# Thirty-six stored expert units, all in high and low parts, in an eight-core attention and expert kernel

## The chip, the cores and the metric

One Trainium2 chip, all eight of its cores. Each core computes one eighth of the output and runs the same program. The time is device microseconds of the slowest core.

## The reference, cut to what matters

The input x is 4 batches of 128 channels, 32 steps and 256 positions. `_ln_c`, `_ln_t` normalise over channels and over the last axis of the tokens, `_bn` is a batch norm with given statistics.

```python
x = x + conv(_ln_c(x))          # attention over channels, gated
t = tokens(x)                   # (4, 8192, 128)
t = t + ffn(_ln_t(t))

def conv(x, Wq, bq, Wk, W1, W2):
    xm = mean over time of x;  q = xm @ Wq.T + bq;  k = xm @ Wk.T
    w = softmax(qh @ kh.T)      # 8 heads, 128 x 128 channels
    y = w @ v
    s = sigmoid(relu(mean(y) @ W1.T) @ W2.T)
    return y * s

def ffn(x, Wr, br, W1, ..., W2, ..., Wo, bo):       # 8 experts, width 128
    w = softmax(mean over the batches(x) @ Wr + br)
    h = relu(_bn(x @ W1[e] + b1[e]))
    h = relu(_bn(h @ W2[e] + b2[e]))
    return sum over e of w[:, e] * (h @ Wo[e] + bo[e])
```

The router's shares `w` are a mean over all four batches, so no expert's output can be weighed before batch 3 is through attention.

## The kernel before, in words

A core holds 32 of the 256 positions, which with 32 steps are 1024 tokens in each of 4 batches. The program has one instruction list for each engine. The order is written out by hand: `PLAN` (line 66) gives every step of every engine a place, `in_order` (line 175) sorts them, and each engine works its list strictly in that order. Semaphores order the engines among each other.

Attention (lines 747 to 844, and the steps of the same names on the other engines) runs batch by batch. Chunks of x come through a ring of four buffers (line 513); VectorE takes their statistics (`stats`, line 1029), GpSimd refines the root and makes a scaled picking matrix (`pick`, line 608), TensorE sums with it (`sum`, line 747). Then follow projections, scores, the softmax, the gate (`gate`, line 1106), the values, the residual sum `x1`, the token norm and its transposition into `xn_hi` and `xn_lo`.

The experts work in units: one batch, one expert and half of the tokens (512 columns) are a unit, so there are 64, sixteen for each batch, and `place(u)` gives batch, expert and half. A product of full precision is made of three fp32r matmuls: high by high, low weight by high, high by low. `layer1` (line 657) writes one of two PSUM banks, ScalarE takes the rectified high part (`relu1`, line 963), the low part comes from VectorE (`low1`, line 1183) or, for odd stored units, from GpSimd (`low1_pool`, line 632). `layer2` (line 674) has bank 2 alone for stored units, and banks 2 and 0 in turn after them (`bank2`, line 320).

The first 32 units (batches 0 and 1) are stored: `relu2` (line 975) writes the result of layer 2 into SBUF, because the router's shares aren't known yet. As the shares land in `w_buf`, GpSimd multiplies each stored unit by them (`weigh_stored`, line 637). Layer 3 of an even stored unit is parted: ScalarE makes a high part (`stored_high`, line 983), GpSimd the low part (`stored_low_even`, line 642), and TensorE three matmuls (lines 712 to 715). Of an odd one it is one plain fp32 matmul (line 708), which the chip runs as two instructions. The 32 units of batches 2 and 3 stay in PSUM: VectorE weighs them there (`weigh`, line 1187), ScalarE takes the high part (`high2`, line 988), VectorE the low part (`low2`, line 1194), TensorE the three matmuls of `layer3` (line 717). Each of the eight sums over experts (batch, half) gathers in a PSUM bank; `add_experts` (line 1202) adds it to `x1`, and SP stores it.

The router's shares go from TensorE through ScalarE to memory (line 551) and come back spread over all partitions by 16 loads into `w_buf` (line 557), expert by expert for the first half, then for the second. Behind the first of them SP loads the same rows as `route_T` (line 561). `bo_rows` (line 854) multiplies them by `bo` once, ScalarE copies the result into `bo_sum`, and GpSimd adds that to `x1` for all four batches (`add_bo`, line 647).

W1 and W2 are scaled on ScalarE (`scale_weights`, line 892), transposed on TensorE and split into parts. Ahead of the first unit TensorE multiplies zeros (`busy`, line 861) wherever it has nothing else to do.

## Time and profile before

| what | value |
| --- | --- |
| three runs | 249.22, 250.65, 250.62 us |
| median | 250.62 us |
| profiled execution | 250.88 us |
| its span, slowest core (7) | 249.1 us |
| spans of the eight cores | 244.5 to 249.1 us |
| busy on core 7: TensorE | 231.0 us, 93% |
| VectorE | 183.8 us, 74% |
| ScalarE | 150.0 us, 60% |
| GpSimd | 133.9 us, 54% |

The span is the time from a core's first to its last instruction; the execution's own time is 1.8 us longer. In the profile PE is TensorE's matmuls, PEld its weight loads, DVE VectorE, ACT ScalarE, POOL GpSimd and SPq the queue from which SP issues loads and stores. L708 is line 708 of the kernel. Matmuls overlap in the pipeline, so that the start of the next says more of their cost than the duration.

### The profile page before, as it was taken

The numbers are of one execution on the slowest core, as the hardware profiler recorded it, in microseconds if no ns is written. First come the engines' busy times: TensorE is split into PE (matmuls) and PEld (weight loads), VectorE is DVE, ScalarE is ACT, GpSimd is POOL, SyncE is SP. The second block draws the span as 40 slices with busy tenths as digits, with TensorE's granted clock in tenths as the row PEclk, the third lists the DMA queues.
The fourth block names the chain that finished last, engine by engine and source line by source line (L and its number), as shares of the span: only waits on it lengthen the run. The fifth ranks groups of instructions, "written<-read, shape, count | busy, mean of one in ns | idle before, by whom it ended". The sixth has DMA issues, their size and how long they took to land.

```text
span 249.1 us, 4869 instructions; the slowest of 8 cores (244.5 to 249.1 us)
## 1 busy us (share of the span) xinstructions
PE 231.0 (93%) x1613; PEld 173.7 (70%) x1613; DVE 183.8 (74%) x493; ACT 150.0 (60%) x372; POOL 133.9 (54%) x187
## 2 busy tenths in 40 slices
PE   8489999999999979999867989999999999999994
PEld 8378878766867666788535665677777667777862
DVE  0596699997999999974677445557899258599882
ACT  2013896687786888878957686625456244474540
POOL 3147103467536483554063224897999999992020
PEclk9859999999999999999999799799999999999999
DMA  6999997408848446002000008980100020101002
GB/s 178 272 305 314 351 328 239 176 3 266 261 151 288 142 186 234 0 3 84 4 1 1 0 9 128 298 252 3 73 13 0 1 87 0 42 1 42 3 0 84
DMA packets 8048, 30.02 MB, mean 121 GB/s; under 512 B 1032, under 2 KB 1104, under 8 KB 6104
## 3 DMA queue, kind: packets, MB, share of 16 engines
q1 hardware_dynamic: 8024, 29.72, 37.9%
q8 instruction: 13, 0.21, 0.3%
q14 instruction: 11, 0.09, 0.1%
HBM read 27.58 MB, written 2.13 MB: 119 GB/s over the span
## 4 chain that ended last, share of the span: by engine, by line
PE 69%; DVE 8%; ACT 8%; DMA 7%; issue 3%; POOL 2%; SPq 2%; DVEq 0%; ACTq 0%; POOLq 0%
DMA w_T_sb<-w_T 7%; PE ps L690 6%; PE ps L693 6%; PE ps L669 6%; PE ps L708 6%; PE ps L691 5%; PE ps L672 5%; PE ps L670 5%; PE ps L760 4%; PE ps L731 3%; PE ps L728 3%; PE ps L729 3%; PE ps L815 3%; PE ps L773 2%; DVE h_lo L1185 2%
## 5 line engine op out<-in xcount | busy, mean ns | idle before, releaser
L1040 DVE BATCH_NORM_STATS2 bn<-ring 128x6 f32<-128x256 f32 x128 | 45.1, 411 | 10.7 <-DMA ring<-x_pos 10.6
L641 POOL TENSOR_TENSOR h<-h,w_buf 128x512 f32<-128x512 f32 x32 | 40.7, 1297 | 3.9 <-DMA w_buf<-route_rows 3.9
L635 POOL TENSOR_TENSOR h_lo<-h_raw,h_hi 128x512 fp32r<-128x512 f32 x16 | 20.7, 1294 | 38.3 <-ACT h_hi L972 38.3
L1185 DVE SCALAR_TENSOR_TENSOR h_lo<-ps,h_hi 128x512 fp32r<-128x512 f32 x48 | 32.4, 684 | 8.9 <-ACT h_hi L974 8.9
L974 ACT ACTIVATE h_hi<-ps 128x512 fp32r<-128x512 f32 x48 | 28.0, 595 | 15.1 <-PE ps L672 9.7
L992 ACT ACTIVATE h_hi<-ps 128x512 fp32r<-128x512 f32 x32 | 19.2, 599 | 26.3 <-DVE ps L1192 24.5
L1192 DVE SCALAR_TENSOR_TENSOR ps<-ps,prm,w_buf 128x512 f32<-128x512 f32 x32 | 23.6, 758 | 12.3 <-PE ps L693 11.9
L690 PE MATMUL ps<-h_hi,w_hi 128*128 128x512 f32 x64 | 29.3, 458 | 0.7 <-ACT h L982 0.2
L645 POOL TENSOR_TENSOR stored_lo<-h,stored_hi 128x512 fp32r<-128x512 f32 x16 | 20.7, 1298 | 15.8 <-ACT stored_hi L987 15.6
L669 PE MATMUL ps<-xn_hi,w_hi 128*128 128x512 f32 x64 | 28.1, 439 | 0.8 <-DVE h_lo L1185 0.6
L693 PE MATMUL ps<-h_lo,w_hi 128*128 128x512 f32 x64 | 26.7, 417 | 0.9 <-DVE h_lo L1185 0.9
L982 ACT ACTIVATE h<-ps,prm 128x512 f32<-128x512 f32 x32 | 21.9, 683 | 9.0 <-PE ps L693 8.6
L864 PE MATMUL ps<-zeros 128*128 128x128 f32 x170 | 25.2, 302 | 1.0 <-POOL zeros L595 1.0
L691 PE MATMUL ps<-h_hi,w_lo 128*128 128x512 f32 x64 | 25.6, 400 | 0.0
L672 PE MATMUL ps<-xn_lo,w_hi 128*128 128x512 f32 x64 | 25.5, 399 | 0.0
L670 PE MATMUL ps<-xn_hi,w_lo 128*128 128x512 f32 x64 | 25.3, 396 | 0.0
L864 PEld LDWEIGHTS ps<-zeros 128*128 128x128 f32 x170 | 22.8, 212 | 3.0 <-issue 1.9
L1199 DVE SCALAR_TENSOR_TENSOR h_lo<-ps,h_hi 128x512 fp32r<-128x512 f32 x32 | 21.8, 688 | 2.3 <-ACT h_hi L992 2.2
L760 PE MATMUL ps<-ring,pick 128*32 128x128 f32 x512 | 18.2, 287 | 5.7 <-POOL pick L617 5.7
L760 PEld LDWEIGHTS ps<-ring,pick 128*32 128x32 f32 x512 | 14.2, 111 | 9.2 <-POOL pick L617 6.7
L499 POOL TENSOR_TENSOR newton<-var,guess 128x16 f32<-128x16 f32 (+1 forms) x16 | 3.5, 220 | 28.7 <-ACT guess L879 28.5
L669 PEld LDWEIGHTS ps<-xn_hi,w_hi 128*128 128x128 f32 x64 | 12.1, 189 | 8.3 <-DVE h_lo L1185 3.1
(145 smaller groups left out, 479.6 us busy)
## 6 DMA issues: line engine op xcount, KB each, us to landing
ring<-x_pos SPq DMA_DIRECT2D x15, 1024.0 KB, 7.1
w_buf<-route_rows SPq DMA_DIRECT2D x16, 256.0 KB, 8.6
x<-x_chan SPq DMA_DIRECT2D x4, 512.0 KB, 11.4
x_own<-x_own_in SPq DMA_DIRECT2D x4, 512.0 KB, 12.1
out<-x SPq DMA_DIRECT2D x8, 256.0 KB, 2.1
ring<-x_pos SPq DMA_DIRECT2D x2, 512.0 KB, 13.9
w_T_sb<-w_T SPq DMA_DIRECT2D x2, 512.0 KB, 15.4
wqk_sb<-wqk_T SPq DMA_DIRECT2D x1, 512.0 KB, 16.9
```

The costliest lines, as they stand in the source:

```text
L641: pool.tensor_tensor(h2[b][:], h2[b][:], w_buf[:, e, columns(j)], ALU.mult).then_inc(stored_weighed, 1)
L669: pe.matmul(z, w_hi[W1][:, e], xn_hi[b][:, columns(j)], start=True, stop=False)
L670: pe.matmul(z, w_lo[W1][:, e], xn_hi[b][:, columns(j)], start=False, stop=False)
L672: pe.matmul(z, w_hi[W1][:, e], xn_lo[b][:, columns(j)], start=False, stop=True).then_inc(z1_full, 1)
L690: pe.matmul(z, w_hi[W2][:, e], h1_hi[:, u % 2], start=True, stop=False)
L691: pe.matmul(z, w_lo[W2][:, e], h1_hi[:, u % 2], start=False, stop=False)
L693: pe.matmul(z, w_hi[W2][:, e], h1_lo[:, u % 2], start=False, stop=True).then_inc(z2_full, 1)
L760: mm = pe.matmul(ws_ps[quad:quad + HD, h // 4], pick[:, b % 2, h, j], chunk_view(k)[:, h, :, j], start=(q == 0 and j == 0 and h < 4), stop ...
L864: pe.matmul(ps[:, 2, 0:P], zeros[:], zeros[:], start=True, stop=True)
L974: act.activation(h1_hi[:, b % 2], z, ACT.Relu).then_inc(h1_hi_ready, 1)
L1040: op = dve.bn_stats(bn6[:, n % 2, h], chunk_view(k)[:, h].rearrange("p c j -> p (c j)"))
L1185: dve.scalar_tensor_tensor(h1_lo[:, b % 2], ps[:, bank1(b)], 0.0, h1_hi[:, b % 2].bitcast(F32), ALU.max, ALU.subtract).then_inc(h1_lo_read ...
```

## The change

It does seven things.

1. 36 units are stored instead of 32: the first four of batch 2 as well. They come first in the order of weighing (`STORED`).
2. All stored units are parted in layer 3 (`WHOLE = 0`). ScalarE makes 36 high parts, with three buffers instead of two; the low parts of the even places stay on GpSimd, those of the odd places are a new step on VectorE (`stored_low_odd`).
3. Layer 2 uses banks 2 and 0 in turn from unit 22 on instead of 32. For that the logits of batch 3 move from bank 0 to bank 3.
4. The term of bo becomes one fp32r matmul of 72 rows in each of the eight sums (`add_bias`), ahead of the sum's last unit. Its rows hold high, low and high parts of bo against high, high and low parts of the shares, so bo and the shares are loaded three times each; two small steps on ScalarE and two on VectorE make the parts. `bo_rows`, `bo_copy` and `add_bo` go.
5. W2 is scaled by GpSimd (`scale_second`) in two pieces, each one product of 128x512.
6. Both pieces of chunk 3, not only the second, have their Newton step and pick on VectorE; of batch 0's keys three instead of two are copied there.
7. The orders of all engines are new. Ahead of the first group of layer 3 stand 42 units of layer 1 and 38 of layer 2 (before: 38 and 36); between batch 3's scores and the router's transposition stand 21 groups of layers 1 and 2 (before: 13). Batch 3's copy of Wo on ScalarE (`high_wo`) comes after the gate's exponential instead of ahead of it, and `low_wo` on GpSimd follows it as before; the layer-2 group between `se1` and `se2` of batch 3 is gone.

```diff
-STORE = 32
+STORE = 36
-STORED_SLOTS = 2
+STORED_SLOTS = 3
+WHOLE = 0
+SECOND_BANK = 22
+BO_ROWS = 2 * HD + E
+HIGH_LOW, LOW_HIGH = slice(HD, HD + E), slice(2 * HD, 2 * HD + E)
-ON_VECTOR = PIECES_OF[CPB - 1] - 1
+ON_VECTOR = (PIECES_OF[CPB - 1] - 2, PIECES_OF[CPB - 1] - 1)
+STORED = tuple(range(2 * UPB, STORE)) + tuple(range(2 * UPB))
...
         def bank2(u):
-            return 2 if u < STORE or u % 2 == 0 else 0
+            return 2 if u < SECOND_BANK or u % 2 == 0 else 0
...
-            bank = tok_ps[:, 0] if b < B - 1 else ps[:, 0]
+            bank = tok_ps[:, 0] if b < B - 1 else att_ps[:, 0]
...
                         if e == 0 and j == 0:
-                            sp.wait_ge(attn_ready, B)
-                            sp.dma_start(route_T[:], route_rows[:]).then_inc(route_T_loaded, 16)
+                            for rows in (slice(0, E), HIGH_LOW, LOW_HIGH):
+                                sp.dma_start(route_raw[rows], route_rows[:]).then_inc(route_T_loaded, 16)
...
+                    if s == "scale_second":
+                        pool.wait_ge(prm_ready, 1)
+                        pool.wait_ge(w_T_loaded[W2], 16)
+                        es = slice(b * E // 2, (b + 1) * E // 2)
+                        pool.tensor_tensor(w_T[W2][:, es], w_T[W2][:, es], scale_all[:, NORM2][:, es].unsqueeze(2).to_broadcast(
+                            [P, E // 2, P]), ALU.mult).then_inc(w2_scaled, 1)
...
-                    if s == "add_bo":
...
+                def add_bias(b, j):
+                    pe.wait_ge(bo_ready, 1)
+                    pe.wait_ge(route_T_ready, 1)
+                    pe.matmul(acc(b, j), bo[:], route_T[:, columns(j)], start=False, stop=False)
...
                     elif u:
-                        pe.wait_ge(logits_added, B)
+                        pe.wait_ge(xm_ready, B)
...
-                    if a % 2:
-                        pe.wait_ge(stored_weighed, a + 1)
-                        pe.matmul(z, wo_raw[:, e], h2[a][:], start=(e == 0), stop=(e == E - 1)).then_inc(stored_added, 1)
+                    last = closing[b, j] == ("layer3_stored", n)
+                    if last:
+                        add_bias(b, j)
+                    if whole(n):
+                        pe.wait_ge(stored_weighed, n + 1)
+                        pe.matmul(z, wo_raw[:, e], h2[a][:], start=(e == 0), stop=last).then_inc(stored_added, 1)
                     else:
...
+                        if a % 2:
+                            pe.wait_ge(stored_lo_odd, (n - WHOLE) // 2 + 1)
+                        else:
+                            pe.wait_ge(stored_lo_even, n // 2 + 1)
+                        pe.matmul(z, wo_hi[:, e], stored_lo[a][:], start=False, stop=last).then_inc(stored_added, 1)
...
+                    if s == "stored_low_odd":
+                        n = 2 * b + 1
+                        dve.wait_ge(stored_hi_ready, parted(n))
+                        dve.tensor_tensor(stored_lo[STORED[n]][:], h2[STORED[n]][:], stored_hi[:, (parted(n) - 1) % STORED_SLOTS].bitcast(F32),
+                                          ALU.subtract).then_inc(stored_lo_odd, 1)
```

## Rows read from the trace of the kernel before

**Rows 1.** Busy time of each engine in four stretches, core 7.
```profile
core 7: us, PE busy (x) PEld busy (x) DVE busy (x) ACT busy (x) POOL busy (x), PEclk, DMA share, GB/s
48.00:118.00 70.00, 67.23 (x677) 50.95 (x675) 62.15 (x210) 55.48 (x147) 39.13 (x76) 1.00 0.43 143
118.00:140.00 22.00, 17.71 (x104) 11.34 (x105) 14.58 (x50) 16.02 (x44) 7.95 (x8) 0.94 0.01 6
140.00:160.00 20.00, 18.94 (x70) 12.22 (x69) 9.98 (x21) 14.88 (x29) 8.26 (x6) 0.93 0.49 101
160.00:246.00 86.00, 85.82 (x340) 62.83 (x339) 63.37 (x96) 40.52 (x72) 64.02 (x49) 0.99 0.14 45
```

**Rows 2.** TensorE in order of time (start us, us, engine, line, what).
```profile
155.13 1.98 PE L860 MATMUL ps<-route_T,bo_sb 8*128 8x512 f32 x4
...
160.54 0.63 PE L728 MATMUL ps<-h_hi,wo_hi 128*128 128x512 f32 x1
...
172.35 0.39 PE L712 MATMUL ps<-stored_hi,wo_hi 128*128 128x512 f32 x1
...
173.04 1.02 PE L708 MATMUL ps<-h,wo_raw 128*128 128x512 f32 x2
...
174.13 0.40 PE L729 MATMUL ps<-h_hi,wo_lo 128*128 128x512 f32 x1
...
245.43 0.39 PE L731 MATMUL ps<-h_lo,wo_hi 128*128 128x512 f32 x1
```

**Rows 3.** SP's queue in order of time, around the loads of w_buf.
```profile
146.78 0.36 SPq L557 DMA_DIRECT2D w_buf<-route_rows  x1
147.19 0.45 SPq L561 DMA_DIRECT2D route_T<-route_rows  x1
...
148.58 1.19 SPq L557 DMA_DIRECT2D w_buf<-route_rows  x2
```

**Rows 4.** The tile w_buf: from the issue of a load to its landing.
```profile
DMA to landing us min/median/max: 6.8/8.6/9.5
```

**Rows 5.** GpSimd in order of time, its first weighings.
```profile
153.62 2.52 POOL L641 TENSOR_TENSOR h<-h,w_buf 128x512 f32<-128x512 f32 x2 [3.15 <-DMA w_buf<-route_rows]
```

**Rows 6.** All engines in order of time, in two short stretches.
```profile
95.84 1.05 POOL L617 TENSOR_TENSOR pick<-rstd,table_sb 128x512 f32<-128x512 f32 x1
...
96.25 0.72 DVE L1167 TENSOR_TENSOR logits<-logits,logits_b 128x64 f32<-128x64 f32 x1
...
127.74 2.38 POOL L631 TENSOR_TENSOR wo_lo<-wo_raw,wo_hi 128x1024 fp32r<-128x1024 f32 x1 [1.74 <-ACT wo_hi L908]
...
128.14 2.06 DVE L1112 TENSOR_SCALAR attn<-attn,gate 128x128 f32<-128x128 f32 x1
...
130.07 1.30 POOL L635 TENSOR_TENSOR h_lo<-h_raw,h_hi 128x512 fp32r<-128x512 f32 x1
```

**Rows 7.** Two lines of VectorE over the whole span: shortest, median and longest.
```profile
L1167 DVE TENSOR_TENSOR logits<-logits,logits_b x3: 224/225/722, 96.2 to 141.1; 128x64 f32<-128x64 f32 x3
...
L1112 DVE TENSOR_SCALAR attn<-attn,gate x4: 287/302/2059, 37.8 to 128.1; 128x128 f32<-128x128 f32 x4
```

**Rows 8.** Groups by line (count | busy us, mean ns | idle before).
```profile
L974 ACT ACTIVATE h_hi<-ps 128x512 fp32r<-128x512 f32 x48 | 28.0, 595 | 15.1 <-PE ps L672 9.7 <-PE ps L693 5.2
L982 ACT ACTIVATE h<-ps,prm 128x512 f32<-128x512 f32 x32 | 21.9, 683 | 9.0 <-PE ps L693 8.6
...
L645 POOL TENSOR_TENSOR stored_lo<-h,stored_hi 128x512 fp32r<-128x512 f32 x16 | 20.7, 1298 | 15.8 <-ACT stored_hi L987 15.6
...
L987 ACT ACTIVATE stored_hi<-h 128x512 fp32r<-128x512 f32 x16 | 10.1, 630 | 3.0 <-POOL h L641 1.4 <-PE ps L715 1.2
L653 POOL TENSOR_TENSOR x<-x,bo_sum 128x1024 f32<-128x1024 f32 x4 | 9.6, 2402 | 0.0
```

**Rows 9.** GpSimd in order of time, the pause after the parameters.
```profile
37.86 0.22 POOL L499 TENSOR_TENSOR newton<-var,guess 128x16 f32<-128x16 f32 x1 [10.42 <-ACT guess L879]
```

**Rows 10.** VectorE in order of time, two low parts and two weighings.
```profile
162.99 1.28 DVE L1185 SCALAR_TENSOR_TENSOR h_lo<-ps,h_hi 128x512 fp32r<-128x512 f32 x2
...
166.76 1.45 DVE L1192 SCALAR_TENSOR_TENSOR ps<-ps,prm,w_buf 128x512 f32<-128x512 f32 x2 [2.49 <-PE ps L693]
```

More of the change, by code:

```diff
@@ L270, in build_program @@
         s_p.close()
-        xn_hi, xn_lo = ([early] + late for early, late in zip(xn_early, xn_late))
+        xn_hi, xn_lo = ([early, second] + late for early, second, late in zip(xn_early, xn_second, xn_late))
         s_l, sb = scope()
@@ L359, in wait_low, with whole, parted, k_first @@
                 eng.wait_ge(signal, n)
+        def whole(n):
+            return n < WHOLE and n % 2 == 1
+        def parted(n):
+            return sum(1 for v in range(n + 1) if not whole(v))
         def columns(j):
             return slice(j * BANK, (j + 1) * BANK)
+        def k_first(b):
+            return HG // 2 if b else HG - 1
         def weights_bank(n, j):
```

343 lines of the change are left out of this document (187 added, 156 removed), and 31 rows, old and new, of the table PLAN.

## The prediction

> **What bounds the kernel now.** I read the stretches first, then the order of TensorE's matmuls, then what each engine does around the loads of the router's weights. The stretches [rows 1] show three regimes. From 48 to 118 us VectorE is busy 62.2 of 70 us (statistics, attention) and TensorE fills in between. From 118 to 160 us, while batch 3 goes through attention and the router, nobody is full: TensorE stands idle for 4.3 us of the first 22 and 1.1 us of the next 20, and its clock averages 0.94 and 0.93, which is time lost too. From 160 us on TensorE is busy 85.8 of 86 us; GpSimd 64.0, VectorE 63.4, ScalarE 40.5.
>
> In that last stretch the start of one matmul to the next tells the price [rows 2]. A group of three parted matmuls (172.35 to 173.04) takes 0.69 us, 0.23 us each; the durations printed (0.39) overlap. A whole unit starts at 173.04, and the second matmul of the next group at 174.13; less one of 0.23 that leaves 0.86 us. So the plain product of an odd stored unit is dearer for TensorE than its three parted ones. Layer 3 begins at 160.54; the last group ends 0.4 us after 245.43, at about 245.85, and the span at 249.1: 3.2 us for the last sum and its store. In between stand 26 groups of layer 1, 28 of layer 2, 48 of layer 3 (102 x 0.69 = 70.4) and 16 whole units (13.8): 84.2 of 85.3 us. This end is TensorE's own work; 1.1 us are gaps.
>
> The sum below is made against the profiled execution (250.88 us: span 249.1 and 1.8 around it), which lies 0.26 us above the median of 250.62.
>
> **The change part by part.**
>
> Matmuls. 16 whole units become groups: 16 x (0.86 - 0.69) = -2.7 us. The bias in rows took 1.98 us in four pieces [rows 2]; now 8 matmuls of 0.23 give 1.8, so this is even. In the new order 42 groups of layer 1 and 38 of layer 2 stand ahead of the first of layer 3 (before: 38 and 36). Behind it remain 22 + 26 + 64 = 112 groups, 77.3 us, with the bias 79.1, and with the old gaps 80.2, against 85.3.
>
> When layer 3 can begin. The first load of w_buf is issued at 146.78, the fifth at about 149.3 [rows 3] and they need 6.8 to 9.5 us [rows 4]; the first weighing starts at 153.62 [rows 5]. The first unstored unit is now number 36, expert 4, so VectorE waits for the fifth load: about 149.3 + 9.3 = 158.6, 5.0 us behind the first. Two more small loads stand in SP's queue ahead of it (0.45 us for one [rows 3]): 5.9 us. With VectorE's 0.95 us beyond the place of that unit in TensorE's order, layer 3 starts 6.85 us after the first weighing.
>
> The first weighing hangs on batch 3. There the gate's product on VectorE ran 2.06 us at 128.14 [rows 6] where the same line otherwise needs 0.29 to 0.30 [rows 7]: it ended as GpSimd's subtraction of Wo (127.74 + 2.38 = 130.12) ended. In the new order Wo's copy comes after the gate's exponential, so this subtraction starts behind the product: -1.76 us; and the layer-2 group between the gate's two products goes away, -0.69. Against that, 21 groups instead of 13 now stand between batch 3's scores and the router. Eight more give ScalarE four layer-1 copies (0.60, odd units two [rows 8]), 3.6 us, and four of layer 2 (0.68), 2.7 us, and ScalarE was busy 16.0 of 22 us there [rows 1]: 22.3, full. Its queue is in order, so the chain's copies can stand behind these. Ends: -2.4 and +2.0 us. I take -1.5, nearer to the rows that are on the chain: first weighing at 152.1, layer 3 at 158.95.
>
> Is TensorE ready by then? It needs 6 groups more than at 160.54 (4.1 us), and no rows of the bias (-2.0): 162.6 less what it recovers of the 5.4 us idle and of the slow clock (6 and 7% of 22 and 20 us, 2.7) [rows 1]. Layer 2 had a single bank until unit 32, each unit waiting for the copy of the one before; two banks from unit 23 remove that wait (TensorE's new wait there is for batch 3's sums, which end well before the unit that needs it). I take half, 4.1 us, so 158.5: in time. If nothing is recovered, layer 3 starts 3.7 us late.
>
> GpSimd. It loses four sums of 2.40 us [rows 8] (9.6) and gains four weighings and two low parts of 1.26 to 1.30 (7.7). Up to the low part of the 25th stored unit it has 26 weighings and 13 low parts, 39 x 1.265 [rows 5] = 49.3; from 152.1, and 0.9 later for the two small loads, this is 202.3. TensorE wants it 66 groups after 158.95, at 204.4. The margin is 2.1 us. Scaling W2 at the start (two pieces, 1.3 us each by the weighing) falls where it waited 10.4 us [rows 9]: nothing, and ScalarE loses eight instructions. If W2 landed late, GpSimd would hold up one pick.
>
> The odd low parts. 18 subtractions of 128x512 with both inputs in SBUF go to VectorE, which the kernel before does not have. Alone I take 0.64 us, as two of the same size took 1.28 [rows 10]. But GpSimd is at work nearly all the time here, and two rows show VectorE held by it: the sum of the logits, both inputs in SBUF, took 0.72 us at 96.25 and ended 0.08 us after the pick on GpSimd (95.84 + 1.05 = 96.89) [rows 6], with 0.22 otherwise [rows 7]. The ends are no wait and one whole GpSimd operation, 1.30. A VectorE instruction arriving at any moment of it waits half: 0.65, so 1.29 each. VectorE's tail is then 24 low parts of layer 1 and 28 of layer 3 at 0.64 (33.3), 28 weighings at 0.72 (20.2 [rows 10]), 8 sums at 0.64 (5.1): 58.6, and 18 x 1.29 = 23.2, in all 81.8. It has from 158.0 to 239.15, 81.15 us: over by 0.7.
>
> The other way round, GpSimd's next operation may wait for VectorE's. In the one row that could show it, GpSimd went on at 130.07 with its usual 1.30 [rows 6], so nothing for a short one; the other end is VectorE's whole 0.64. I take 0.3: 12 odd ones until the 25th unit, 3.6 us, less the margin of 2.1: 1.5 us late. With 0.64 it is 5.6. The two delays lie side by side, so I count the larger, 1.5.
>
> The Trainium skill says the same as these rows and more: in SBUF — State Buffer, section "Who interferes with whom", a VectorE instruction with two SBUF inputs contends with a GpSimd instruction that reads SBUF, and whichever issues second blocks fully. By that rule GpSimd would pay the whole 0.64, and the sum below would be 4.1 us higher; the one row on GpSimd's side is too short to decide.
>
> Cheap edits. Each ScalarE high part takes 0.63 [rows 8]; 20 more are 12.6 us, four fewer of layer 3 give back 2.4, in a stretch where ScalarE idles 45 of 86 us. Clearing two more buffers and the second Newton step on VectorE fall before the first layer-1 group, where loads are awaited. The parts of bo and the router rows are small, and used only as a sum closes.
>
> Sum: 158.95 + 80.2 + 1.5 + 3.2 = 243.85; with 1.8 around it 245.65, less 0.26 for the median: **245.4 us**, 2.1% below before.
>
> **The rivals.**
> *VectorE's odd parts cost no wait:* 243.9; with the full gain on the chain, 243.0. For it: the order could send them into GpSimd's gaps. Against: GpSimd has hardly any gaps after 170 us.
> *ScalarE delays batch 3's chain:* the first weighing at 155.6 instead of 152.1, +3.5: 248.9, within 1%, which is about what a measurement of this kernel can tell from no change. For it: the 22.3 of 22 us. Against: much of that work can be done earlier, since the start loses W2's scaling.
> *GpSimd pays as much as VectorE:* behind every odd part its next operation waits the whole 0.64, 5.6 us late at the 25th unit: 249.5. For it: it has no gap in which to hide; against: 130.07 [rows 6]. This is the skill's rule of the shared port.
> *VectorE becomes the bound of the tail:* each odd part waits for a whole GpSimd operation, 1.94 each, 34.9 us, 93.5 in all: 12.4 us more than it has, 256.3. It ends slower than before from 1.63 us each (6.7 us over), by 1% from 1.76. For it: both engines are full, so requests meet always; against: an even mix of arrivals gives half.
> *The second bank recovers nothing:* layer 3 at 162.6, +3.7, which gives GpSimd its margin, so not 1.5 on top: 247.5.
>
> **How the numbers follow.** Forecast 0.33, no wait 0.20, ScalarE 0.14, GpSimd pays 0.14, no recovery 0.05, VectorE the bound 0.10, 0.04 for others. Range 241 to 253: below it the chain and the wait both go well and the clock stays up, above it lies most of the VectorE case. Faster than 248.1: 0.29 of the first, 0.20, and 0.11 of the third to fifth, whose terms may be smaller: 0.60. Slower than 253.1: the VectorE case, and 0.07 where the third and fourth meet: 0.17. The rest 0.23.
>
> **What would show it.** Right: groups of 0.69 us through the tail without whole units; the first weighing near 152; odd subtractions between 0.6 and 1.9 us, with ends at the ends of GpSimd operations; short gaps of TensorE waiting for GpSimd's low parts about 190 to 205 us. Wrong: a gate product that is still 2 us, a first weighing after 154, VectorE over 95% busy in the tail with TensorE waiting for it, or odd parts that all take 0.64.

## The result, and the profile after the change

The changed kernel is slightly slower: 251.8 us median of 20 runs, against 250.3 us for the kernel before over the 20 runs it shared the chip with. The ratio is 1.0056 with an interval of 1.0036 to 1.0076. Forecast was 245.4 us, so the sign was wrong. Ratios here and below leave disturbed executions out. Where an experiment's time is given in us, it is its ratio times 250.3. The profiled execution took 250.63 us (span 248.8, core 7), the quickest of the 20.

The four stretches, to be held against [rows 1]:

```profile
48.00:118.00 70.00, 67.43 (x685) 50.73 (x685) 63.37 (x216) 54.88 (x150) 39.53 (x76) 1.00 0.44 151
118.00:140.00 22.00, 21.21 (x130) 15.09 (x127) 14.04 (x53) 19.82 (x51) 7.81 (x6) 1.00 0.01 2
140.00:160.00 20.00, 15.98 (x60) 10.13 (x60) 9.41 (x17) 15.14 (x30) 8.28 (x10) 0.91 0.51 73
160.00:246.00 86.00, 82.92 (x347) 63.43 (x346) 78.54 (x106) 48.87 (x87) 72.08 (x52) 1.00 0.22 52
```

The columns are TensorE's matmuls and weight loads, VectorE, ScalarE, GpSimd, clock, DMA. From 118 to 140 us TensorE is now busy 21.2 of 22 us at full clock (before: 17.7 at 0.94). It loses that again from 140 to 160 us: 4.0 us idle and a clock of 0.91. In the last stretch it idles 3 us, where it idled 0.2.

Where the second loss lies, TensorE in order of time (the third figure of a row is the duration, the bracket the idle time before it and who ended it):

```profile
153.49 0.40 PE L709 MATMUL ps<-xn_lo,w_hi 128*128 128x512 f32 x1
156.69 0.79 PE L727 MATMUL ps<-h_hi,w_hi 128*128 128x512 f32 x1 [2.80 <-ACT h L1034]
...
160.62 0.39 PE L756 MATMUL ps<-stored_hi,wo_hi 128*128 128x512 f32 x1
...
161.08 0.39 PE L762 MATMUL ps<-stored_lo,wo_hi 128*128 128x512 f32 x1
163.29 0.47 PE L780 MATMUL ps<-h_hi,wo_hi 128*128 128x512 f32 x1 [1.82 <-ACT h_hi L1046]
...
172.72 0.40 PE L756 MATMUL ps<-stored_hi,wo_hi 128*128 128x512 f32 x1
...
173.42 0.40 PE L780 MATMUL ps<-h_hi,wo_hi 128*128 128x512 f32 x1
...
245.21 0.39 PE L783 MATMUL ps<-h_lo,wo_hi 128*128 128x512 f32 x1
```

One group of layer 3 runs at 160.62. The first unstored unit, number 36, starts at 163.29; before, the first unstored unit started at 160.54 [rows 2]. From there on an odd stored unit takes 0.70 us (172.72 to 173.42). The last matmul starts at 245.21 and ends at 245.60.

What it waited for, seen on ScalarE, VectorE and GpSimd:

```profile
154.53 1.06 ACT L1058 ACTIVATE route_T<-route_raw 72x1024 fp32r<-72x1024 f32 x1 [2.48 <-DMA route_raw<-route_rows]
...
155.62 1.76 DVE L1239 TENSOR_TENSOR route_T<-route_raw,route_T 8x1024 fp32r<-8x1024 f32 x1 [2.75 <-ACT route_T L1058]
...
161.76 1.44 DVE L1261 SCALAR_TENSOR_TENSOR ps<-ps,prm,w_buf 128x512 f32<-128x512 f32 x2 [2.00 <-DMA w_buf<-route_rows]
...
153.43 1.27 POOL L680 TENSOR_TENSOR h<-h,w_buf 128x512 f32<-128x512 f32 x1 [2.63 <-DMA w_buf<-route_rows]
...
159.63 1.29 POOL L684 TENSOR_TENSOR stored_lo<-h,stored_hi 128x512 fp32r<-128x512 f32 x1 [3.34 <-ACT stored_hi L1041]
```

Two things stand in the way at once. ScalarE's copy of the router rows for the bias, in order in its queue, waits for its small loads; behind it wait the unit copies for which TensorE idles from 153.9 to 156.7. And VectorE's first weighing waits for the fifth load of w_buf until 161.76. GpSimd's first weighing, at 153.43, is where it was [rows 5]. The other cores are not all like core 7. On cores 0, 1, 3, 5 and 6 TensorE's waits ahead of the first group of layer 3 are at most 1.0 us each, and it then waits 2.4 to 4.2 us in front of unit 36: there the fifth load is nearly the whole loss.

### The profile page after: what moved, and what is told of

Read it like the earlier page. It is cut to its first block, busy times and chain, and to the rows that moved or that the text cites. A ratio compares the mean times of both kernels' runs of the same rounds, so it can differ in the third digit from the quotient of the medians.

```text
span 248.8 us, 4954 instructions; the slowest of 8 cores (244.3 to 248.8 us)
## 1 busy us (share of the span) xinstructions
PE 227.6 (91%) x1629; PEld 175.4 (70%) x1629; DVE 198.0 (80%) x508; ACT 157.7 (63%) x385; POOL 143.7 (58%) x190
## 4 chain that ended last, share of the span: by engine, by line
PE 41%; DMA 16%; POOL 15%; DVE 10%; issue 9%; ACT 5%; SPq 1%; DVEq 0%; POOLq 0%; ACTq 0%
DMA ring<-x_pos 13%; POOL h L680 12%; PE ps L727 4%; PE ps L818 4%; PE ps L706 4%; DVE bn L1095 4%; PE ps L730 3%; PE ps L728 3%; PE ps L709 3%; PE ps L707 3%; DVE x_pos L1179 3%; DMA w_buf<-route_rows 2%; POOL stored_lo L684 2%; PE ps L831 2%; PE ps L762 2%
## 5 line engine op out<-in xcount | busy, mean ns | idle before, releaser
L680 POOL TENSOR_TENSOR h<-h,w_buf 128x512 f32<-128x512 f32 x36 | 51.1, 1440 | 3.0 <-DMA w_buf<-route_rows 3.0
L1249 DVE SCALAR_TENSOR_TENSOR h_lo<-ps,h_hi 128x512 fp32r<-128x512 f32 x46 | 31.3, 681 | 9.7 <-ACT h_hi L1024 9.6
L673 POOL TENSOR_TENSOR h_lo<-h_raw,h_hi 128x512 fp32r<-128x512 f32 x18 | 23.4, 1299 | 25.9 <-ACT h_hi L1022 25.7
L1024 ACT ACTIVATE h_hi<-ps 128x512 fp32r<-128x512 f32 x46 | 27.3, 596 | 14.8 <-PE ps L730 12.1
L1041 ACT ACTIVATE stored_hi<-h 128x512 fp32r<-128x512 f32 x36 | 22.1, 631 | 11.9 <-POOL h L680 5.9
L684 POOL TENSOR_TENSOR stored_lo<-h,stored_hi 128x512 fp32r<-128x512 f32 x18 | 24.8, 1380 | 7.1 <-ACT stored_hi L1041 7.1
L1034 ACT ACTIVATE h<-ps,prm 128x512 f32<-128x512 f32 x36 | 24.4, 687 | 6.0 <-PE ps L730 5.5
L1261 DVE SCALAR_TENSOR_TENSOR ps<-ps,prm,w_buf 128x512 f32<-128x512 f32 x28 | 20.5, 755 | 5.4 <-PE ps L730 3.1
L1254 DVE TENSOR_TENSOR stored_lo<-h,stored_hi 128x512 fp32r<-128x512 f32 x18 | 23.2, 1296 | 0.6 <-ACT stored_hi L1041 0.5
L1046 ACT ACTIVATE h_hi<-ps 128x512 fp32r<-128x512 f32 x28 | 16.5, 599 | 11.3 <-DVE ps L1261 10.3
L527 POOL TENSOR_TENSOR newton<-var,guess 128x16 f32<-128x16 f32 x15 | 3.4, 225 | 30.5 <-ACT guess L930 30.4
```

The costliest lines, as they stand in the source:

```text
L680: pool.tensor_tensor(h2[a][:], h2[a][:], w_buf[:, e, columns(j)], ALU.mult).then_inc(stored_weighed, 1)
L684: pool.tensor_tensor(stored_lo[STORED[n]][:], h2[STORED[n]][:], stored_hi[:, (parted(n) - 1) % STORED_SLOTS].bitcast(F32), ALU.subtract).t ...
L1249: dve.scalar_tensor_tensor(h1_lo[:, b % 2], ps[:, bank1(b)], 0.0, h1_hi[:, b % 2].bitcast(F32), ALU.max, ALU.subtract).then_inc(h1_lo_read ...
```

## The experiments

Three theories went in. A: the bias' steps hold their queues. B, widened to C: layer 2's two banks are filled by units 36 and 37, which can't leave before loads five and six land, so TensorE runs dry; and A stands beside it. D: batch 3's chain is longer than before. The forecast's odd parts and second bank were tried as well.

**1 to 4: one wait at a time.**

```diff
e1  -    "route_low": (173,),        "route_high": (152,),
    +    "route_low": (193.5,),      "route_high": (171.5,),
e2  -                    for e in range(E):
    +                    for e in (0, 4, 1, 5, 2, 3, 6, 7) if j == 0 else range(E):
e3  both, and the three loads of route_raw behind the last load of w_buf
e4  (kernel before)
    -            return 2 if u < STORE or u % 2 == 0 else 0
    +            return 2 if u < 22 or u % 2 == 0 else 0
    -            bank = tok_ps[:, 0] if b < B - 1 else ps[:, 0]
    +            bank = tok_ps[:, 0] if b < B - 1 else att_ps[:, 0]
```

> The changed kernel with one thing moved: ScalarE's copy of the router rows and VectorE's subtraction behind it go down their queues, to just before the bias is first used. Theory A (these two steps, which I had costed at nothing, hold their engines in order while the small loads land): ScalarE idles 2.5 us less at 152 us, VectorE 2.8 us less at 153, the first matmul of layer 3 (160.62) comes at about 157.5 and the time falls by about 3 us, from 251.8 to 248.8. Theory B (the fifth load of w_buf, which unit 36 needs, sets the start of layer 3): the idle time moves but VectorE's first weighing stays at 161.8 and the group of unit 36 at 163.3; the time stays within 0.7 us of 251.8. If A is only half, the units' work in front of layer 3 is done earlier and TensorE simply waits longer for unit 36.

> The changed kernel with one thing moved: among the first eight loads of w_buf, expert 4 (which the first unstored unit needs) is issued second, then 1, 5, 2, 3, 6, 7. Theory B: VectorE's first weighing comes 1.5 to 4 us earlier than 161.8; as ScalarE's copies of the high parts are still behind the router rows, the group of unit 36 starts at about 161.3 instead of 163.3 and the time falls by about 2 us, to 250. Theory A: the first weighing is earlier, but the first matmul of layer 3 stays at 160.6 and the time within 0.7 us of 251.8. GpSimd's second weighing may come 0.6 us later.

> Both moves together, and the three small loads of the router rows behind all sixteen of w_buf. If A and B each hold the start of layer 3 (the later of two waits, so that neither alone is worth much), the first matmul of layer 3 comes at about 157 and the group of unit 36 at about 158, 5 us before the changed kernel's, and GpSimd's first low part at 156.5 instead of 159.6; the time falls by 3 to 5 us, to 247 to 249, below the kernel before. If the changed kernel's loss lies in the tail instead (odd low parts against GpSimd), the earlier start is given back there and the time falls by less than 1.5 us.

> The kernel before with the second bank for layer 2 from unit 23 and nothing else of the change (batch 3's logits move to another bank for it). My forecast's step: TensorE recovers half of what it loses between 118 and 160 us, so its idle time there (5.4 us) falls by 2 us or more; the first weighing at 153.6 sets the start of layer 3 all the same, so the time falls by no more than 1 us, to 249.3 to 250.3. Rival (in this order the single bank is not what TensorE waits for): idle time and time unchanged within 0.4 us.

Measured: e1 1.0224 (1.0175 to 1.0274), e2 1.0028 (0.9996 to 1.0060), e3 1.0270 (1.0191 to 1.0348), e4 1.0004 (0.9974 to 1.0034). No theory had expected e1 to be 4 us slower than the changed kernel. Its profile (core 4, the slowest) shows why, TensorE and VectorE first, then TensorE's clock:

```profile
157.37 0.39 PE L762 MATMUL ps<-stored_lo,wo_hi 128*128 128x512 f32 x1
162.94 0.77 PE L780 MATMUL ps<-h_hi,wo_hi 128*128 128x512 f32 x1 [5.17 <-ACT h_hi L1046]
...
176.18 0.61 PE L692 MATMUL ps<-route_T,bo_parts 72*128 72x512 f32 x1 [3.27 <-DVE route_T L1239]
...
161.40 1.42 DVE L1261 SCALAR_TENSOR_TENSOR ps<-ps,prm,w_buf 128x512 f32<-128x512 f32 x2 [5.35 <-DMA w_buf<-route_rows]
```

```profile
157.00:163.00 6.00, 0.83 (x5) 0.38 (x3) 1.59 (x3) 0.74 (x2) 2.66 (x3) 0.98 1.00 161
163.00:167.00 4.00, 4.00 (x11) 3.13 (x12) 3.79 (x5) 2.03 (x5) 2.96 (x3) 0.61 0.94 225
```

TensorE is at layer 3 by 156.9 (after the change 159.0 on this core, 160.6 on core 7), and then waits 5.2 us for unit 36, whose load lands no sooner. That is B. The rest is of my making: the bias, now placed too late, waits 3.3 us, and after each wait TensorE runs at the lower clock for a while (granted clock 0.61 on average from 163 to 167 us, groups of 1.28 us). So e1 spoils its own answer on A. e3 has the same late bias (TensorE waits 4.7 us for it on the slowest core) and says as little. e2 alone gains 0.3% on the changed kernel, and the two intervals overlap. In e4 the second bank alone gives nothing: TensorE is busy 17.4 of the 22 us from 118 on, as in [rows 1].

**5 to 8: the first unstored unit takes the first load; odd parts tried in three forms.** In e5 the four additional stored units are the last of batch 2, not the first.

```diff
e5  -STORED = tuple(range(2 * UPB, STORE)) + tuple(range(2 * UPB))
    +STORED = tuple(range(E)) + tuple(range(2 * UPB, STORE)) + tuple(range(E, 2 * UPB))
     def place(u):
    +            if 2 * UPB <= u < 3 * UPB:
    +                u = 2 * UPB + (u - STORE) % UPB
     ... (second half's loads begin with expert 4; sums opened and closed by the first and last group in TensorE's order)
e6  = e5 with route_low at 186.5, route_high at 165.5, route_raw loaded behind the first eight of w_buf
e7  = e6 with
    -dve.tensor_tensor(stored_lo[...], h2[...], stored_hi[...], ALU.subtract)
    +dve.tensor_scalar(stored_lo[...], h2[...], 2.0 ** -13, None, ALU.mult)
e8  = e6 with WHOLE = STORE (no odd high and low parts)
```

> The changed kernel with the four additional stored units taken from the end of batch 2 (second half, experts 4 to 7) instead of its start, so that the first unstored unit needs expert 0, the first load of w_buf, as in the kernel before; GpSimd starts with batch 0; the loads of the second half begin with expert 4. The work and the order of every engine's steps are the same. Theory C (the two banks of layer 2 are filled by the first two unstored units, which stay there until loads five and six land, so TensorE runs dry; the router rows' copy holds ScalarE beside it, and the later of the two counts): the fifth load is gone, but the copy still holds the units before, so the group of the first unstored unit starts at about 160.8 instead of 163.3 and the time falls by 1 to 2.5 us, to 249.3 to 250.8. Rival (the loss is in the tail): no change within 0.5 us of 251.8.

> The same, and the router rows for the bias are loaded behind the first eight loads of w_buf, copied by ScalarE and subtracted by VectorE about twelve steps later in their queues (earlier than in the run where the bias then waited 4.1 us for them). Theory C: both waits are gone, the group of the first unstored unit starts at 156.5 to 158 (5 us before the changed kernel's 163.3), and the time falls by 4 to 5 us, to 247 to 248, below the kernel before (ratio 0.99). Rival: GpSimd, which starts no earlier than its first load, becomes late in the tail and takes back more than half: 249 to 250.

> The run before this one in the list (first load, router rows late) with VectorE's odd low parts replaced by a scaling of the same tile (one SBUF input instead of two, same shape and output): this leaves out the subtraction of the high part. Theory: two SBUF inputs are what meets GpSimd. Then an odd part takes 0.6 to 0.7 us instead of 1.3, GpSimd's weighings return from 1.44 to 1.30 us, VectorE and GpSimd end 11 and 6 us less busy, and the time is 1 to 2.5 us below that of the run with both moves. Rival (the tail's small gaps have another cause, or GpSimd's slack hides them): busy times fall but the time stays within 0.5 us.

> The run with both moves, with the 18 odd stored units multiplied whole as in the kernel before: no odd low parts on VectorE, 18 fewer high parts on ScalarE. By my forecast's term each whole unit costs TensorE 0.17 us more, 18 of them 3.1 us; what VectorE and GpSimd lose to each other in the tail (gaps of some 2 us) is given back, so the time is 1 to 2 us above that of the run with both moves. If the odd parts cost nothing on the path, it is 3 us above; if they cost as much as they save, the same within 0.5 us.

Measured: e5 1.0002 (0.9964 to 1.0040), e6 0.9968 (0.9936 to 1.0000), e7 0.9880 (0.9829 to 0.9930), e8 0.9923 (0.9889 to 0.9957). e5 came as C expects: 1.4 us better than the changed kernel (the two intervals just overlap), level with before. e6 brings layer 3 forward as expected; here TensorE, VectorE and ScalarE of its slowest core:

```profile
156.00 0.39 PE L758 MATMUL ps<-stored_hi,wo_hi 128*128 128x512 f32 x1
...
156.70 0.39 PE L780 MATMUL ps<-h_hi,wo_hi 128*128 128x512 f32 x1
...
167.67 0.50 PE L764 MATMUL ps<-stored_lo,wo_hi 128*128 128x512 f32 x1 [1.40 <-DVE stored_lo L1255]
...
155.06 1.41 DVE L1262 SCALAR_TENSOR_TENSOR ps<-ps,prm,w_buf 128x512 f32<-128x512 f32 x2
...
163.62 1.06 ACT L1059 ACTIVATE route_T<-route_raw 72x1024 fp32r<-72x1024 f32 x1 [2.24 <-DMA route_raw<-route_rows]
```

At the start of layer 3 nothing waits for a load, and the first unstored unit starts 5.3 us sooner than after the change (medians over the cores, 161.4 and 156.1). But the time falls by 2.2 us, not 4 to 5: most is given back in the tail, as the rival of e6 said. In that profile TensorE's groups behind the first unstored unit exceed 0.69 us each by 5.6 to 8.0 us in all on the eight cores, against 3.0 to 4.6 in the changed kernel. The rival's cause, GpSimd, is not the only one. The second wait was moved and not removed: the router rows are now loaded late, and ScalarE's copy of them (163.62) waits for them on seven of the eight cores, up to 2.24 us. On core 7 some 5 of the 8.0 us lie within 10 us behind that copy, the wait at 167.67 among them. e7, e8, e14 and e18 carry the same wait, up to 2.9, 4.5, 3.3 and 4.2 us of it. It is plainest in e8, which has no odd parts: core 2, without the wait, loses 0.7 us in its tail, core 7, with 4.45 us of it, 6.9 us, and its span is 247.8 us against 240.7 to 244.8 on the others. A version with e6's places and early loads of the router rows was not run. e8 points to the odd parts as well: with them gone the kernel is not slower but 0.45% faster (intervals overlapping), though by my term each whole unit costs TensorE 0.17 us more. e7, which leaves out the subtraction, is 0.9% faster than e6, but its parts still took 1044 ns on average, not the 600 to 700 expected.

**9 to 12: the chain of batch 3, and fewer odd parts.**

```diff
e9   = e6 with
     "key_rows": -(..., 198)  +(..., 195.5)     "exp":    -(..., 112)  +(..., 108.5)
     "se_exp":   -(..., 118)  +(..., 115.5)     "attn_T_copy": -(..., 121)  +(..., 118.5)
     "route_copy": -(140,)    +(138.5,)
e10  = e8 with the same five;  e12 = the changed kernel with the same five
e11  = e10 with WHOLE = 24: the last 6 odd units parted
```

> The run with both moves (first load, router rows late) with the chain of batch 3 put ahead of the units' copies: on ScalarE the second half of the exponentials directly behind the first, the gate's exponential ahead of two copies, the copy of the transposed attention ahead of Wo's and a unit's copy, the copy of the router rows ahead of the last normalisation; on TensorE the key rows ahead of two groups. By the medians over cores, from the last centring to the first load of w_buf takes 31.9 us before the change and 35.5 after it. Theory D (the new order put two layer-1 copies and one of layer 2 between the halves of the exponentials, +2.5 us, and Wo's copy ahead of the attention's, +0.9): that stretch returns to 32.5 to 33.3 us, the first weighing comes 2 to 3 us earlier. If the chain then sets the end, the time falls by 1.5 to 2.5 us to 247; if TensorE's own work up to layer 3 is the later one by now, or GpSimd in the tail, by less than 0.7.

> The same with the odd stored units whole (no odd low parts on VectorE). Without them the tail has no wait for VectorE and few for GpSimd, so an earlier start is kept: 1 to 2 us below the run with odd units whole and the old chain (248.2), so 246.2 to 247.2, and below the run with the chain alone.

> The same chain, with the first 12 odd stored units whole and the last 6 parted: those 6 stand where GpSimd is about to run out of work. If the odd parts harm through GpSimd's lateness, the last 6 cost nothing and save 6 x 0.17 = 1 us against all odd whole; if they harm by VectorE's own time, the two runs are alike within 0.5 us.

> The changed kernel with the chain's order alone. Theory D with C: the chain comes 2 to 3 us earlier, the first load and with it the fifth too, the group of unit 36 starts at about 160.8 instead of 163.3 (slowest core) and the time falls by 1.5 to 2.5 us to 249.3 to 250.3, level with the kernel before. If the start of layer 3 is held by TensorE's order and the router rows' copy, the time falls by less than 0.7 us.

Measured: e9 1.0169 (1.0126 to 1.0212), e10 1.0093 (1.0061 to 1.0125), e11 1.0058 (1.0028 to 1.0089), e12 1.0217 (1.0173 to 1.0260). Theory D as I had it fell: each is 4 us or more slower than its counterpart. The chain had become longer, not shorter. The table gives, from the instructions of all eight cores of a profile, the median time of a step after the start of batch 3's centring (for e12, e14, e17 and the two kernels):

```
                                     before  after   e12    e14    e17
key rows start on TensorE              9.8   12.3   11.2   12.3   11.2
second half of exponentials ends      10.4   13.8   11.5   13.8   11.5
gate's exponential starts             15.0   17.5   18.5   17.5   17.5
gate's last product ends              17.7   18.4   19.4   18.4   20.4
transposed attention copied           18.4   19.9   21.4   19.9   22.5
router's shift ends                   28.1   31.4   35.6   31.4   34.0
first load of w_buf issued            31.9   35.5   39.6   35.5   38.1
centring starts, us of the span      112.0  110.3  110.1  110.1  111.1
```

In e12 the exponentials end 2.3 us sooner, as meant. But three queues are in order, and the copies of units that I put behind the chain's steps on ScalarE stand ahead of its next step on TensorE. e12, core 5, ScalarE and TensorE:

```profile
129.82 0.17 ACT L985 ACTIVATE se_exp<-ps 128x1 f32<-128x1 f32 x1 [1.22 <-PE ps L862]
129.89 1.26 ACT L1034 ACTIVATE h<-ps,prm 128x512 f32<-128x512 f32 x2
132.62 0.28 ACT L989 ACTIVATE attn_T<-ps 128x128 f32<-128x128 f32 x1 [1.47 <-PE ps L865]
...
130.62 0.50 PE L727 MATMUL ps<-h_hi,w_hi 128*128 128x512 f32 x1 [0.84 <-ACT h L1034]
...
132.17 0.41 PE L865 MATMUL ps<-table_sb,attn 128*128 128x128 f32 x1
...
134.56 0.80 PE L706 MATMUL ps<-xn_hi,w_hi 128*128 128x512 f32 x1 [0.70 <-ACT h_raw L1020]
```

The gate's exponential waits 1.22 us for its matmul in front of two copies, for which in turn TensorE waits before it can transpose the attention; then ScalarE waits 1.47 us for that.

What these runs do show is what the chain is worth. The first load, in us of the span (medians over cores), came 5.4 us later in e9 than in e6, 4.5 later in e10 than in e8, 4.3 later in e12 than after the change; the times rose by 5.0, 4.3 and 4.0 us. With the last six odd units parted (e11 and e17 below, against e14) it is 4.8 and 2.9 us later and 5.4 and 4.2 us slower. By the intervals each of these differences of time is good to about 1.3 us, so a microsecond of chain costs about a microsecond of time.

**13 to 16: four questions that were left.**

```diff
e13  = e8 with "key_rows" at 195.5, "exp" at 108.5, "layer1" of unit 24 at 195.7, its "low1" at 152.5
e14  = e6 with WHOLE = 24 (12 odd units whole, the last 6 parted)
e15  = the changed kernel with route_low at 186.5 and route_high at 165.5
e16  = the changed kernel with WHOLE = STORE
```

> The run with both moves and odd units whole, with one place of batch 3's chain made shorter in all queues at once: the second half of the exponentials directly behind the first on ScalarE, unit 24's layer 1 behind the key rows on TensorE, its low part between the two sums of the gate on VectorE (in the runs with the chain moved it stayed ahead of them and held VectorE). Theory D, mended (the chain is late because layer-1 and layer-2 work of units stands inside it in the three in-order queues; moving it in one queue only moves the wait): from the last centring to the first load of w_buf 35.5 us becomes 33 to 34, and as the runs with the chain moved show that lateness goes nearly whole into the time (4.5 to 5.4 us of it cost 3.8 to 4.9), the time falls by 1 to 2 us, to 246.2 to 247.2 from 248.2. If it is again no shorter, the wait is in another place of the chain.

> The run with both moves, the first 12 odd stored units whole, the last 6 parted. If the odd parts harm because VectorE and GpSimd block each other while GpSimd is the later one, the last 6 save 6 x 0.17 = 1.0 us against all odd whole: 247.2. If they save nothing (as 0.3 us with the moved chain suggests), 248 to 248.3.

> The changed kernel with the router rows' copy and subtraction moved to the middle place alone (before the second odd part, so that the bias does not wait as it did with the late place); loads as in the changed kernel. Theory C: TensorE comes to layer 3 four us earlier, finds the two banks full until the fifth load, and the group of unit 36 starts where it did (161 to 163 on the late cores): the time stays within 0.7 us of 251.8. If the copy alone were the loss, 248.

> The changed kernel with its 18 odd stored units whole, nothing else. By my forecast's two terms (0.17 us each on TensorE, 3.1; 1.5 of GpSimd's lateness given back) the time would rise by 1.6 us to 253.4. With the start late as it is, the gaps of the tail are 3.6 to 3.9 us, of which the odd parts' share goes: if that share is the 1.1 us by which odd whole was better than parted with both moves, plus the 3.1, the time falls to 250.7.

Measured: e13 0.9962 (0.9913 to 1.0012), e14 0.9844 (0.9811 to 0.9876), e15 1.0097 (1.0064 to 1.0130), e16 1.0023 (0.9992 to 1.0055). e13 is not shorter: the first load is issued 37.5 us after the centring (e8: 35.5), since VectorE waits for unit 24's low part between the gate's sums. e14 is the best version: 246.4 us, 1.6% below the kernel before, and 0.8% below all odd whole (the 6 x 0.17 us of TensorE would be 0.4%; the rest is not explained). e15: the bias' steps alone, out of the way, bring nothing; the time is rather above the changed kernel's. e16: with odd units whole the changed kernel comes to 250.9, as the lower of its two expectations (250.7) said, not the 253.4 of my forecast's terms; the intervals of the two kernels still overlap.

**17 and 18: the chain once more, and what in the odd part meets GpSimd.**

```diff
e17  = e14 with "key_rows" at 195.5, "exp" at 108.5, unit 24's "layer1" at 195.7 and "low1" at 154.5,
       "se1" at 199.5, "se2" at 200.5, "se_exp" at 114.5
e18  = e6 with
    -dve.tensor_tensor(stored_lo[...], h2[...], stored_hi[...], ALU.subtract)
    +dve.tensor_scalar(stored_lo[...], h2[...], 2.0 ** -13, 0.0, ALU.mult, ALU.add, accum_out=odd_sum[:, b:b + 1])
```

> The run with the last six odd units parted, and the chain of batch 3 shortened in all three queues: second half of the exponentials directly behind the first; unit 24's layer 1 behind the key rows, and its low part behind both sums of the gate and the gate's input; the gate's two small matmuls ahead of units 26 and 24, its exponential ahead of unit 26's copy. Theory D, mended (what made the last attempt longer was unit 24's low part, waited for between the two sums of the gate): the gate's exponential comes 1 to 2 us earlier than 17.5 us after the centring, the first load at 33.5 to 34.5 us instead of 35.5, and the time falls by 0.8 to 1.5 us, to 245 to 245.7 from 246.5. If the stretch stays at 35 or above, the chain's length in this order is not to be had by such moves, and its cause stays open.

> The run with both moves and the odd low parts replaced by a scaling of the same tile, now in the form that also writes its sum (a scratch column; the subtraction is left out as in the run with one input, where the scalings still took 417 to 1559 ns, 1044 on average, and GpSimd's weighings 1347). If it is the second of VectorE's paths to SBUF that meets GpSimd, and the plain scaling takes it too for speed, this form takes an even 0.65 to 0.75 us, GpSimd's weighings fall to 1285 as with odd units whole, and the time is level with the one-input run (247.0) or up to 1 us below. If any reading of SBUF by VectorE meets GpSimd, the parts stay uneven between 0.65 and 1.8 us. The Trainium skill says the first: in SBUF — State Buffer, section Who interferes with whom, a VectorE instruction with one SBUF input outside the modes that use both ports does not contend, and scalings may enter such a mode, but not the form that writes its accumulator; no row here shows which mode an instruction ran in.

Measured: e17 1.0012 (0.9978 to 1.0046), e18 0.9851 (0.9802 to 0.9899). In e17 the gate's input is 1.0 us sooner, and the gate's product 2.0 us later: now VectorE waits for unit 26's low part. Three attempts at shortening the chain each moved its wait to another queue. That units' work inside the chain delays it fits all of them, but a version without that delay was not made, so this stays argued.

e18, which like e7 leaves out the subtraction, came as expected. The 18 odd parts (shortest, median, longest) in the changed kernel, in e7 and in e18:

```profile
L1254 DVE TENSOR_TENSOR stored_lo<-h,stored_hi x18: 683/1261/1842, 164.5 to 240.7; 128x512 fp32r<-128x512 f32 x18
```

```profile
L1255 DVE TENSOR_SCALAR stored_lo<-h x18: 417/1034/1559, 158.7 to 238.5; 128x512 fp32r<-128x512 f32 x18
```

```profile
L1256 DVE TENSOR_SCALAR_CACHE_REDUCE stored_lo<-h x18: 673/678/687, 157.0 to 237.5; 128x512 fp32r<-128x512 f32 x18
```

The same tile, read by the same engine beside the same GpSimd work: two inputs wait up to 1.16 us beyond the shortest, one input in the plain form up to 1.14, one input in the form with the sum never. The Trainium skill says this in SBUF — State Buffer, section "Who interferes with whom": one SBUF input outside the modes with two ports does not contend, and a scaling can enter such a mode except in the form that writes its accumulator. The rows agree; which mode an instruction ran in, no row shows. Reading the sum is one more instruction of 0.08 us each. The time is 1.2% (2.9 us, by the intervals good to 1.5) below e6: about that is what the meeting of the odd parts with GpSimd costs once layer 3 starts early.

## Why the prediction was wrong

The step that failed is the start of layer 3: 158.95 us in the forecast, 163.29 in the profile for the unit meant. Three of its terms were wrong: the chain of batch 3 (-1.5 us), the fifth load of w_buf (5.9 us behind the first weighing) and the bias' steps (put at nothing). Behind it the odd parts cost more than their term, which about cancels what they save.

The sum went from 158.95 us for the start of layer 3 to 243.85 us for the span; the profile has 248.8. The 4.95 us between them, term by term on the same core: first weighing 153.43 instead of 152.1, +1.3; from there to VectorE's weighing of unit 36 8.3 us instead of 5.9, +2.4; from that to its group 1.5 instead of 0.95, +0.6; one stored group done before, -0.7; gaps in the tail 3.9 instead of 2.6 (from 163.29 to 245.60 is 82.3 us, less 111 groups and the bias, 78.4), +1.3; the end 3.2 as forecast. Together 4.9. The start of layer 3 carried most of it. This execution lies 1.2 us below the kernel's median of 251.8; what the others lose beyond it no trace shows.

**The chain of batch 3 (forecast -1.5 us): wrong in sign.** The mechanism I put first did come true, the gate's product is free of GpSimd's subtraction:

```profile
129.68 0.29 DVE L1168 TENSOR_SCALAR attn<-attn,gate 128x128 f32<-128x128 f32 x1
```

It took 2.06 us [rows 6]. But the additional groups made the chain longer in other places. Before the change first, VectorE's first sum for the gate; then the same after it, with TensorE, ScalarE and the router's subtraction:

```profile
123.56 0.29 DVE L1091 CUSTOM_DVE_ANT_0 attended<-probs,ps 128x128 f32<-128x128 f32 x1 [1.72 <-PE ps L795]
```

```profile
125.14 0.29 DVE L1147 CUSTOM_DVE_ANT_0 attended<-probs,ps 128x128 f32<-128x128 f32 x1 [0.43 <-PE ps L853]
...
123.91 1.16 PE L853 MATMUL ps<-xm_T,head_rows 64*128 64x128 f32 x16
...
121.29 0.40 ACT L1012 ACTIVATE logits_raw<-ps 128x256 f32<-128x256 f32 x1
121.55 0.72 ACT L1034 ACTIVATE h<-ps,prm 128x512 f32<-128x512 f32 x1
...
123.88 0.36 ACT L981 ACTIVATE probs<-ps,neg_top 128x128 f32<-128x128 f32 x1
...
141.56 1.36 POOL L673 TENSOR_TENSOR h_lo<-h_raw,h_hi 128x512 fp32r<-128x512 f32 x1
...
142.06 0.94 DVE L1231 TENSOR_TENSOR logits<-logits,route_max 128x64 f32<-128x64 f32 x1
```

By the table the chain is 2.5 us later at the key rows and at the gate's exponential, and the gate's product gives back 1.8. ScalarE does work for units and the router between the halves of the exponentials (to 123.88), but the sums for the gate wait for the key rows on TensorE, before and after. Between the scores and the key rows stand four groups instead of two, and the key rows start 6.2 us behind the scores instead of 4.4. Moved ahead of two groups, they come 1.1 us sooner (e12). No run moved the exponentials alone. ScalarE's share is plain further on: the copy of the attention, now behind Wo's copy and a unit's, takes 0.9 more. The steps from there to the logits take 1.0 more. The router's subtraction takes 0.7 more (0.94 us above; another instruction of this shape needs 0.225 [rows 7]): it ends 0.08 us after a low part on GpSimd, as the sum of the logits did in [rows 6]. Small steps take 0.3. By the medians the chain is 3.6 us longer; on core 7, where it took 34.25 us before, 1.3. It begins 1.75 us earlier (core 7: 0.9), which I had not forecast, so the first load comes 1.2 us later (medians, 144.5 to 145.7; core 7 0.3) and not 1.5 sooner. The sign of this term was in my own count, 21 groups instead of 13. I charged them to ScalarE alone (22.3 of 22 us; measured 19.8) and weighed the rows on the chain itself above them.

**The fifth load (forecast 5.9 us behind the first weighing): mechanism right, size wrong.** The 5.0 us came from one core's rows. Over the eight cores of the same profile of before the fifth load lands 5.1 to 8.8 us after the first, median 7.5, and mine was the shortest. After the change it is 6.8 to 10.1, median 8.65, with three small loads behind the first; in e6, where these come later, 6.8. SP's queue and the landings, beside [rows 3, 4]:

```profile
147.10 0.37 SPq L587 DMA_DIRECT2D w_buf<-route_rows  x1
147.51 1.37 SPq L591 DMA_DIRECT2D route_raw<-route_rows  x3
148.92 14.90 SPq L587 DMA_DIRECT2D w_buf<-route_rows  x15
```

```profile
DMA to landing us min/median/max: 6.0/11.5/13.0
```

What I had not seen is why it matters so much to TensorE: both banks of layer 2 hold units waiting for that load and the next. The kernel with that wait taken away (e5) is 1.4 us faster, at the edge of the intervals.

**The second bank and TensorE's readiness (158.5): right, but lost on core 7 behind 140 us.** The stretch from 118 us shows the recovery (3.5 us of idle time and the clock). The first group of layer 3 starts at 156.2 by the median of the cores and at 160.62 on core 7, behind the bias' steps. The second bank alone does not give the recovery in the order of before (e4).

**"The parts of bo and the router rows are small": wrong.** They hold ScalarE 2.5 and VectorE 2.8 us, and TensorE waits 2.8 us behind them. That its removal alone brings nothing (e15) is since the fifth load lands later still; with that gone the step from e5 to e6 is worth some 0.9 us (intervals overlapping), and there the wait comes back in another place.

**The odd parts: VectorE's price right, GpSimd's near, consequence wrong.** Groups by line, columns as in [rows 8], of the changed kernel:

```profile
L680 POOL TENSOR_TENSOR h<-h,w_buf 128x512 f32<-128x512 f32 x36 | 51.1, 1440 | 3.0 <-DMA w_buf<-route_rows 3.0
L684 POOL TENSOR_TENSOR stored_lo<-h,stored_hi 128x512 fp32r<-128x512 f32 x18 | 24.8, 1380 | 7.1 <-ACT stored_hi L1041 7.1
L1254 DVE TENSOR_TENSOR stored_lo<-h,stored_hi 128x512 fp32r<-128x512 f32 x18 | 23.2, 1296 | 0.6 <-ACT stored_hi L1041 0.5
```

and of e8, without odd parts:

```profile
L681 POOL TENSOR_TENSOR h<-h,w_buf 128x512 f32<-128x512 f32 x36 | 45.4, 1285 | 2.0 <-DMA w_buf<-route_rows 2.0
L685 POOL TENSOR_TENSOR stored_lo<-h,stored_hi 128x512 fp32r<-128x512 f32 x18 | 23.7, 1318 | 15.6 <-ACT stored_hi L1041 15.6
```

VectorE pays 1.296 us for each, forecast 1.29. GpSimd pays 36 x 0.155 and 18 x 0.062 us, 6.7 in all, 0.37 for each odd part; forecast 0.3, and 0.64 by the rule that the second one blocks fully. How they pay, in order of time on core 7 of the changed kernel:

```profile
178.83 1.60 DVE L1254 TENSOR_TENSOR stored_lo<-h,stored_hi 128x512 fp32r<-128x512 f32 x1
...
178.59 1.28 POOL L680 TENSOR_TENSOR h<-h,w_buf 128x512 f32<-128x512 f32 x1
179.84 1.75 POOL L684 TENSOR_TENSOR stored_lo<-h,stored_hi 128x512 fp32r<-128x512 f32 x1
```

Sixteen of the 18 odd parts there end 0.55 us after the end of the GpSimd instruction that ran as they began (one more 0.48), and 15 of the GpSimd instructions that follow take 1.73 to 1.76 us where the others take about 1.29 (one 1.51). The last odd part meets none and takes 0.683. So VectorE waits for the running instruction to end, and the next one on GpSimd pays 0.45. The Trainium skill's rule (SBUF — State Buffer, "Who interferes with whom") thus holds for who blocks; the full 0.64 is not what GpSimd pays. Whole to parted saves TensorE what I said (0.70 for 0.86 us). But I put the harm at 1.5 us in the 25th unit alone, and with the start mended it is 2.9, good to 1.5 (e18 against e6): about as much as the 2.7 the change saves. In the changed kernel, whose layer 3 starts late, parting gives nothing (e16: if anything, 0.3% the other way): with the odd units whole the excess over the price of the groups in core 7's tail falls from 3.7 to 0.4 us, and the whole units cost TensorE about as much. That GpSimd's lateness is the path by which the harm arrives is argued from e14, where parts at the end of its work gain.

Of the rivals, the delayed chain holds in kind; the first weighing, 153.43, lies between the forecast's 152.1 and its 155.6. GpSimd paying the whole 0.64, odd parts without a wait and VectorE as the bound do not: 0.37, 1.296 and 78.5 us busy of 86.

## What to carry to other kernels

Before counting a gain behind a late start, find the last wait at that start on every core, not on the profiled one alone: before the change the fifth load landed 5 to 9 us behind the first on cores that run the same program. When a wait is removed, look for the second one under it, and check that a moved step does not wait at its new place; here each of two was worth nothing or little without the other, and one came back in the tail. Work moved from TensorE to VectorE should be checked against GpSimd's busy share: where GpSimd is busy throughout, put such work only where it is about to run out (e14), or in a form that doesn't meet it (e18).

## What the runs showed of the hardware

Three forms of a VectorE instruction on the same 128x512 tile beside a busy GpSimd took 683 to 1842, 417 to 1559 and 673 to 687 ns; the form with the shortest single instruction is not the one with the shortest median there. The first of these ended 0.55 us after the end of the running GpSimd instruction, and the GpSimd instruction that followed took 1.73 to 1.76 instead of about 1.29 us. Loads of 256 KB into w_buf, the second to fifth issued about 0.5 us apart, land in steps (on core 7 after the change 1.6, 5.2, 5.8 and 8.4 us behind the first). And a wait of TensorE costs more than its length: after 5.2 us of it (e1) the granted clock was 0.61 on average over the next 4 us, and a group took 1.28 us and later 0.69 again, at the lower and the higher of the two levels of 1.2 and 2.4 GHz.
